# A graph softmax's subtraction of the maxima, on VectorE or on GpSimd between two runs of gathers

**Profile.** How to read it: one execution, slowest core, us unless ns; L and a number is a source line. 1 busy time by engine, 2 the same in 40 slices (tenths; PEclk the granted TensorE clock), 3 DMA queues, 4 the chain that set the end, 5 groups by cost and what they waited for, 6 DMA issues and landing times. The chain is left out here.

```text
span 1383.3 us, 23856 instructions
## 1 busy us (share of the span) xinstructions
PE 1249.7 (90%) x6804; PEld 808.8 (58%) x6805; DVE 1106.4 (80%) x2258; ACT 735.9 (53%) x1237; POOL 754.7 (55%) x858
## 2 busy tenths in 40 slices
PE   6999987989999999999993999999999476999985
PEld 2555544545555555555552888877777244777762
DVE  8999887999999999999998998888888954112216
ACT  5555434889898999989993010000000653555541
POOL 1300017766666666666625777777777502656541
PEclk9999997999999999999995999999999676999998
DMA  9133338998888888888847899888887165434478
GB/s 249 74 127 142 118 137 293 316 278 283 278 294 289 299 295 285 299 273 302 291 146 182 267 371 313 265 269 270 260 270 234 52 226 170 137 132 134 130 254 326
DMA packets 141701, 322.60 MB, mean 233 GB/s; under 512 B 30163, under 2 KB 46279, under 8 KB 141595
## 3 DMA queue, kind: packets, MB, share of 16 engines
q0 software_dynamic: 62816, 212.87, 46.9%
q1 hardware_dynamic: 74524, 103.15, 22.0%
q10 hardware_dynamic: 4256, 5.24, 1.1%
HBM read 255.27 MB, written 65.93 MB: 232 GB/s over the span
## 5 line engine op out<-in xcount | busy, mean ns | idle before, releaser
L1308 PE MATMUL m_ps<-msg,hot 128*128 128x260 f32 x1344 | 306.8, 389 | 14.6 <-SPq L1106 14.2
L1308 PEld LDWEIGHTS m_ps<-msg,hot 128*128 128x128 f32 x1344 | 256.5, 193 | 64.9 <-issue 25.7
L929 PE MATMUL gs_ps<-room,hot_t 128*128 x1008 | 276.9, 384 | 6.1 <-DVE hot_t L783 4.0
L1146 POOL DMA_INDIRECT rows<-he_d,target x234 | 239.5, 1024 | 75.0 <-issue 64.3
L1005 ACT ACTIVATE rows<-rows,raw_a 128x512 f32<-128x512 f32 x336 | 273.5, 814 | 11.2
L1226 DVE TENSOR_TENSOR msg<-rows,room 128x512 f32<-128x512 f32 x336 | 213.6, 690 | 39.8 <-DMA rows<-he_d,target 38.2
L794 DVE TENSOR_TENSOR rows<-rows 128x512 f32<-128x512 f32 x336 | 229.5, 683 | 3.2 <-ACT rows L1005 2.8
L1003 ACT ACTIVATE rows<-d_ps 128x512 f32<-128x512 f32 x336 | 196.0, 583 | 63.1 <-PE d_ps L942 62.0
L765 POOL DMA_INDIRECT x_sb<-table_d,target x150 | 148.2, 988 | 80.6 <-PE d_ps L942 48.9
L1163 ACT COPY room<-m_ps 128x520 f32<-128x520 f32 x20 | 11.8, 592 | 298.5 <-PE m_ps L1308 298.5
L929 PEld LDWEIGHTS gs_ps<-room,hot_t 128*128 128x128 bf16 x1008 | 92.4, 98 | 121.3 <-issue 79.0
(11 more groups left out here) (342 smaller groups left out, 1827.2 us busy)
## 6 DMA issues: line engine op xcount, KB each, us to landing
rows<-early_d SPq DMA_DIRECT2D x84, 256.0 KB, 4.1
early_d<-x_sb SPq DMA_DIRECT2D x51, 256.0 KB, 5.4
x_sb<-local_d SPq DMA_DIRECT2D x84, 128.0 KB, 5.2
early_d<-rows SPq DMA_DIRECT2D x33, 256.0 KB, 5.4
table_d<-rows POOLq DMA_DIRECT2D x10, 520.0 KB, 3.3
both_d<-rows POOLq DMA_DIRECT2D x10, 520.0 KB, 4.3
he_d<-he SPq DMA_DIRECT2D x20, 256.0 KB, 2.0
both_d<-he SPq DMA_DIRECT2D x20, 256.0 KB, 2.3
```

What stands on the lines that cost most here:

```text
L929: pe.matmul(gs_ps[:, use(n, t) % 3, :], h, hrs[:, bass.ds(blk, 1), piece, :].rearrange("p a f -> p (a f)"), start=(piece == 0), stop=(piec ...
L1146: pool.indirect_dma_start(g[:, r, t, :, :, :].rearrange("p c h d -> p (c h d)"), None, he_d, bass.IndirectOffsetOnAxis(ap=k["target"][:, q ...
L1308: last = pe.matmul(m_ps[:, bass.ds(slot[t], 1), j, 0:HEADS // 2 * HW].rearrange("p a f -> p (a f)"), hot[:, r, t, :], halves[:, r, t, j, : ...
```

**Old kernel.**

| | before |
|---|---|
| time, median of 3 runs | 1384.74 us (1383.82 to 1389.72) |
| the profiled execution's own time | 1385.07 us |
| its span in the profile | 1383.3 us |
| TensorE busy | 1249.7 us (90%) |
| VectorE busy | 1106.4 us (80%) |
| ScalarE busy | 735.9 us (53%) |
| GpSimd busy | 754.7 us (55%) |
| backward scans and subtractions of the softmax | 738.4 to 754.7 us |
| gathers of the message stage issued | 760.5 to 1070.7 us |

**Reference program.**

```python
alpha = jax.nn.leaky_relu(score, negative_slope=ALPHA)
alpha_t = alpha.T
m = jax.ops.segment_max(alpha_t, src, num_segments=N)
ex = jnp.exp(alpha_t - m[src])
denom = jax.ops.segment_sum(ex, src, num_segments=N)[src]
att = ex / (denom + EPS)
msg = att[:, :, None] * jnp.transpose(h_e[:, dst], (1, 0, 2))
out = jax.ops.segment_sum(msg, src, num_segments=N)
```

**Modification.** The subtraction of five of the six strips goes from VectorE to GpSimd, which makes it after 8 of its 18 gathers ahead and before the other 10. VectorE keeps the subtraction of the last strip (columns 0 to 511), and goes from a strip's scan straight to the next strip. The counter `ask` carries the ends of the scans to GpSimd, and ScalarE waits for `shift_done` or, for the last strip, for `ask`.

```diff
+        BEFORE_SHIFTS = 8
...
             for n in range(AHEAD):
                 q = message_tile(n)
                 for t in range(GT - 1):
+                    if n * (GT - 1) + t == BEFORE_SHIFTS:
+                        for i in range(TG - 1):
+                            lo, hi = (TG - 1 - i) * LC, (TG - i) * LC
+                            pool.wait_ge(ask, 3 + i)
+                            pool.tensor_tensor(al[:, lo:hi], al[:, lo:hi], fw[:, lo:hi], ALU.subtract).then_inc(shift_done, 1)
                     pool.indirect_dma_start(k["msg_rows"][:, n, t * F:(t + 1) * F], None, he_d,
                                             bass.IndirectOffsetOnAxis(ap=k["target"][:, q + t:q + t + 1], axis=0)).then_inc(k["msg_rows_in"][n], 16)
...
-                link(dve.tensor_tensor_scan(fw[:, lo:hi][:, ::-1], pen[:, lo + 1:hi + 1][:, ::-1], fw[:, lo:hi][:, ::-1],
-                                            after, ALU.add, ALU.max))
-                dve.tensor_tensor(al[:, lo:hi], al[:, lo:hi], fw[:, lo:hi], ALU.subtract).then_inc(shift_done, 1)
+                dve.tensor_tensor_scan(fw[:, lo:hi][:, ::-1], pen[:, lo + 1:hi + 1][:, ::-1], fw[:, lo:hi][:, ::-1],
+                                       after, ALU.add, ALU.max).then_inc(ask, 1)
+                dve.wait_ge(ask, 2 + TG - tg)
+            dve.tensor_tensor(al[:, 0:LC], al[:, 0:LC], fw[:, 0:LC], ALU.subtract).then_inc(ask, 1)
...
-                act.wait_ge(shift_done, n + 1)
+                if tg > 0:
+                    act.wait_ge(shift_done, n + 1)
+                else:
+                    act.wait_ge(ask, 3 + TG)
```

**Effect.** The edit cost 0.82% of the run time.

| | before | changed |
|---|---|---|
| time, median of 10 runs each | 1384.39 us (1382.70 to 1389.72) | 1396.75 us (1394.97 to 1400.64) |
| ratio to before | | 1.0082 (95% interval 1.0067 to 1.0097) |
| the profiled execution's own time | 1385.07 us | 1401.55 us |
| its span in the profile | 1383.3 us | 1399.8 us |
| first backward step of the softmax starts | 738.38 us | 738.19 us |

The kernel became slower by about 12 us. The ratio is estimated from all runs and is not the quotient of the medians: the means of the ten runs each, 1385.45 and 1396.83 us, are 11.4 us apart, the medians 12.4 us. The profiled execution of the changed kernel is 5 us longer than its median, so its trace is used for the softmax and for the start of the message stage, and the size of the loss is taken from the medians.

The account below looks back on a forecast made before the run. The prediction took GpSimd's message-stage gathers as the bound: ninth gather 9.1 us later, less the 4.05 us wait, starts the train 5.0 us later; less 0.7 us, 1384.7 + 4.3 = 1389.0 us, range 1384.8 to 1391.8 us.

Parts of the forecast that it names:

- the message stage is paced by the gathers: Message stage: GpSimd's 234 gathers of 1024 ns never stop, so the end moves with the moment their train starts.
- a strip at 2.1 us on VectorE: Softmax: a strip takes 2.1 us without its subtraction, GpSimd's 1.36 us operation keeps up, VectorE ends some 3.0 us earlier.
- the ten gathers ahead that are left: Between softmax and message stage: these and the small operations behind them keep their length, after a ninth gather 9.1 us later.
- the slack of 4.05 us: Head of the message stage: GpSimd's former 4.05 us wait for VectorE absorbs part of the delay; train starts 5.0 us later.
- 0.7 us taken off for a faster train: Message stage: 0.7 us off the loss, for a slightly faster train of gathers while the DMA queues are less crowded.
- The rival of the prediction: Message stage: VectorE and TensorE set the pace, six groups cover GpSimd's delay, 3.0 us gained, 1381.7 us; no separate chance given.

**Why the prediction was right and wrong.**

The forecast was 1389.0 us (1384.8 to 1391.8), a loss of 4.3 us; the kernel took 1396.75 us against 1384.39 us, a loss of 12.4 us (ratio 1.0082, interval 1.0067 to 1.0097). The way was right and the size was not: "slower by over 0.5%" had been given a chance of 0.14.

**The main cause, as measured.** GpSimd's 234 gathers of the message stage, one train without a stop, pace that stage. The change makes GpSimd wait for five of VectorE's scans between its eighth and its ninth gather ahead, and so all later gathers start later. With that pause alone, and all six subtractions on VectorE as before, the kernel took 1393.17 us against 1386.10 us (ratio 1.0078, interval 1.0053 to 1.0103), and in a second comparison 1394.07 us against 1385.25 us (1.0064, 1.0052 to 1.0076). By the medians that is 7.1 and 8.8 us of the changed kernel's 12.4 and 11.7 us, by the means of the runs 9.3 and 8.8 us of its 11.4 us. What is left goes, by the traces, with the two engines holding each other up, which starts the train another 2.4 us later; the times alone do not settle this share, as the intervals of the two kernels overlap.

**Right: the message stage is paced by the gathers, so an early finish of VectorE is worth nothing.** In all eight traces the reciprocals that follow the last products start 6.3 to 6.7 us after the last gather starts (before: 1076.23 - 1069.74 = 6.5 us, changed: 1089.98 - 1083.47 = 6.5 us), whatever VectorE's start. Counted from the first backward step of the softmax (VectorE's operation ahead of the first backward scan), the first gather of the message stage and the time stood like this:

| kernel | first gather after | VectorE's first product after | ratio of times |
|---|---|---|---|
| before | 22.14 us | 19.98 us | 1 |
| subtractions left out, no pause | 23.84 us | 16.98 us | 1.0008 |
| pause, with a fill that reads nothing | 28.40 us | 16.97 us | 1.0033 |
| pause alone | 31.39 us | 19.97 us | 1.0078 and 1.0064 |
| subtractions after all 18 gathers | 32.69 us | 30.53 us | 1.0091 |
| changed kernel | 33.83 us | 22.41 us | 1.0082 and 1.0076 |

The time goes with the first column within the intervals, and not with the second: the kernel with the fill has VectorE 3.0 us ahead of before and is slower, and the last two differ by 8.1 us in VectorE's first product and not measurably in time.

**Wrong: a strip at 2.1 us on VectorE, with GpSimd's operation of about 1.36 us hidden beside it.** This step failed. The subtraction took 1.26 us on GpSimd, near the size taken for it, but it was not beside VectorE's work: VectorE's step of 0.75 us became 1.85 us, and a scan of 1.28 us became 2.32 us, each longer by about 1.1 us. The strip took 3.21 us, more than the 2.70 us with the subtraction on VectorE. With a GpSimd operation in its place that only writes, the strip took 2.10 us. VectorE did not come out of the softmax 3.0 us earlier, as forecast, but began its first product 2.4 us later (22.41 us after the first backward step, against 19.98 us). So the ninth gather was 754.51 - 741.51 + 0.19 = 13.2 us later (0.19 us because the softmax began that much sooner in this trace), and not 9.1 us: the fifth scan, taken to end at 748.9 us, ended at 753.0 us. The Trainium skill, page "SBUF — State Buffer", section "Who interferes with whom", says that a VectorE instruction with two SBUF inputs contends with a GpSimd instruction that reads SBUF, and not with one that only writes it. The trace agrees on both halves: 1.85 us beside the subtraction, 0.75 us beside the fill.

**Wrong: the ten gathers ahead that are left, and the small operations behind them, keep their length.** From the ninth gather to GpSimd being ready for the message stage took 741.51 to 756.47 us = 14.96 us before, and 754.51 to 772.02 us = 17.5 us now: 2.5 us more. Pushed back, the last gathers ran beside VectorE's multiplications of the message stage and took 1.11 to 1.60 us each, where 0.95 and 1.15 us took turns before, and four small operations on 128x32 elements took 2.30 us instead of 1.28 us.

**Right: the slack of 4.05 us is absorbed once.** GpSimd had waited 4.05 us for VectorE ahead of the train, and now does not. The sum for the train's start, in measured terms: 13.2 + 2.5 - 4.05 = 11.7 us, against the 5.0 us forecast. That is 6.7 us of the 8.1 us by which the loss was missed; another 0.7 us is the term that follows, and the last 0.7 us are less than the runs can tell.

**Wrong, but small: 0.7 us taken off for a faster train.** No run shows this term for the change. From its first to its last start the train took 1069.74 - 760.52 = 309.2 us before and 1083.47 - 772.02 = 311.5 us in the changed kernel (310.5 us in its second trace). In the kernels with the pause alone it did get shorter (307.7 and 306.8 us), as with the fill (307.5 us) and with the subtractions after all 18 gathers (306.3 us). So single traces do not follow the train's start exactly: counted from the first backward step, the reciprocals came 13.9 and 12.7 us later than before in the changed kernel (its train started 11.7 us later), 7.8 and 6.9 us with the pause alone (9.3 us), and 7.7 us with the subtractions after all 18 gathers (10.6 us). From the reciprocals to the end of the span there were another 307.1 us before and 306.9 to 310.1 us in the other seven traces. Why the trains differ in length, and whether these up to 3 us behind the stage belong to the change, stays open.

**The rival of the prediction** (VectorE and TensorE pace the stage, the six groups ahead cover the delay, 1381.7 us) fell: VectorE's waits for gathered rows grew from 38.2 to 48.0 us and TensorE's idle time in the stage from 14.6 to 21.3 us, and with the subtractions left out VectorE was 3.0 us early and no time was gained. The lead of six groups covers a delay for a while, but an engine that never stops cannot win it back. The rival was not far off, though: TensorE was busy for 306.8 us in this stage before, and the train took 309.2 us from its first to its last start, so faster gathers would have gained little by this reading; no run tests it.

**What to carry to other kernels.**

Before work is moved to an engine that is idle for the moment, look at what that engine does next: if its later train of work paces a long stage, a pause now is paid at the end, less only the slack at the train's head, and 10 us of waiting for another engine is a cost like 10 us of work. Do not count on an elementwise GpSimd operation with SBUF operands being hidden beside VectorE operations with two SBUF operands: here 1.26 us of it added 1.04 to 1.10 us to VectorE's, and a strip became longer (3.21 us against 2.70 us) by the move that was to shorten it. And do not take even the freed time of VectorE as given: it packs VectorE's operations closer, and GpSimd's gathers beside them slowed down (1.80 us each instead of 0.95 and 1.15 us).

**What the runs showed of the hardware.**

- A GpSimd `tensor_tensor` of 128x512 f32 took 1.26 us. The VectorE operation that met it took 1.85 us instead of 0.75 us, or 2.32 us instead of 1.28 us, while ScalarE's exponentials stayed at 0.63 us. A GpSimd fill of 128x511 f32 took 0.52 us and stretched nothing.
- A gather issued by GpSimd took 0.95 us with VectorE idle, and 1.80 us when scans of 1.28 us and steps of 0.75 us followed each other on VectorE with 0.04 us between them. In every such pair the gather started within a scan (743.15 in a scan from 742.91 to 744.19) and ended with the step behind it (744.95 against 744.99). Before, with a subtraction in each strip, gathers started at other points of the strip and took 0.95 and 1.15 us in turn. That would fit a gather that waits, shortly after its start, for the end of the VectorE operation then running; this is a guess, and no run here isolates it.
